# Moving batch 1's residual, norm and query projection behind more row maxima in a decoder layer

### Which function is being tuned?

```python
x = x + attn(layernorm(x))              # 8 heads, 2 key heads, window 32, a sink
q = layernorm(x)                        # then, with 16 heads of width 8:
qh, kh, vh = heads(q @ Wq.T), heads(ctx @ Wk.T), heads(ctx @ Wv.T)
p = softmax(einsum('bhqd,bhkd->bhqk', qh, kh) / sqrt(8))
x = x + merge(einsum('bhqk,bhkd->bhqd', p, vh)) @ Wo.T
x = x + ffn(layernorm(x))               # router, top 2 of 8, gate and up, down
```

### Which lines change?

Batch 1's residual with its moments (residual1) moves from step 0 to step 3 of VectorE's list, behind row maxima 2 and 3, and its normalisation from step 1 to step 4, behind row maximum 4. The turn of the normalised tile (xn2) moves from step 4 to step 6 and the queries (q2) from step 5 to step 8, on all engines; at step 6 the first unit's maxima now use bank 7 ahead of both. On Pool the split of unit 0's maxima moves ahead of the inverse deviation (rstd) of batch 1.

```diff
-        X1_STEP = 0
-
-        BACKGROUND = {4: ("xn2", 1), 5: ("q2", 1), 28: ("o2T", 0), 29: ("y2", 0), 32: ("xn3", 0), 33: ("router", 0), 36: ("cwT", 0), 37: ("bias", 0)}
+        X1_STEP = 3
+
+        BACKGROUND = {6: ("xn2", 1), 8: ("q2", 1), 28: ("o2T", 0), 29: ("y2", 0), 32: ("xn3", 0), 33: ("router", 0), 36: ("cwT", 0), 37: ("bias", 0)}
...
                 if k == 1:
                     split_keys1()
+                    split_max(pool, 0)
                 if k == 2:
-                    for u in range(UNITS - 1):
+                    for u in range(1, UNITS - 1):
                         split_max(pool, u)
```

### What did one profiled run look like?

One profiled execution on the slowest core, in us unless ns is written; L12 is line 12 of the kernel. 1 busy time (PEld: TensorE's weight loads), 2 busy tenths in 40 slices (PEclk: granted clock), 3 DMA queues, 4 the chain that ended last, 5 costly groups with the idle time before them and its releaser, 6 DMA issues.

```text
span 151.2 us, 3157 instructions
## 1 busy us (share of the span) xinstructions
PE 123.3 (81%) x1108; PEld 75.6 (50%) x1108; DVE 119.8 (79%) x303; ACT 80.3 (53%) x176; POOL 44.0 (29%) x85
## 2 busy tenths in 40 slices
PE   0199798646155999999998997999999996899962
PEld 0065487232011443443443543456787895788851
DVE  6533977779797989899999377564789998999973
ACT  3021822751030778888987678695455652655610
POOL 8260001007220122022021214244444562554530
PEclk9999999999855589999999999999999999999999
DMA  4999304846421751000000000000000000010001
GB/s 130 330 362 341 94 4 66 173 83 100 87 58 23 153 87 27 11 0 9 4 0 7 4 4 0 0 4 0 4 0 0 0 4 0 0 35 2 0 4 35
DMA packets 8255, 8.49 MB, mean 56 GB/s; under 512 B 808, under 2 KB 6320, under 8 KB 8240
## 3 DMA queue, kind: packets, MB, share of 16 engines
q1 hardware_dynamic: 7952, 7.47, 20.7%
q10 hardware_dynamic: 288, 0.82, 1.7%
HBM read 4.75 MB, written 0.26 MB: 33 GB/s over the span
## 4 chain that ended last, share of the span: by engine, by line
PE 50%; DVE 31%; issue 5%; ACT 5%; POOL 4%; DMA 2%; DVEq 0%; POOLq 0%; ACTq 0%
PE ps L1014 10%; PE ps L971 7%; PE ps L987 6%; PE ps L1029 5%; DVE m L748 5%; PE ps L1048 4%; PE ps L1032 4%; DVE big L729 4%; DVE big L710 3%; DVE xbo L740 3%; DMA xs<-x 2%; PE ps L859 2%; DVE xn L533 2%; ACT big L482 2%; DVE big L713 1%
## 5 line engine op out<-in xcount | busy, mean ns | idle before, releaser
L748 DVE TENSOR_REDUCE m<-ps 128x2 f32<-128x1024 f32 x32 | 38.1, 1222 | 3.5 <-PE ps L971 3.0
L457 ACT ACTIVATE pT<-ps 128x512 f32<-128x512 f32 x64 | 34.8, 598 | 7.8 <-PE ps L987 7.5
L313 POOL TENSOR_TENSOR big<-big 128x256 f32<-128x256 f32 x32 | 25.0, 781 | 33.4 <-DVE big L713 33.4
L971 PE MATMUL ps<-kst,qst 64*128 64x512 bf16 x64 | 20.4, 438 | 6.3 <-DVE m L748 5.2
L1029 PE MATMUL ps<-xnT,wexp 128*128 128x256 f32 x64 | 20.3, 398 | 1.7 <-DVE big L710 1.7
L987 PE MATMUL ps<-qst,kst 64*128 64x256 bf16 x128 | 20.8, 285 | 0.9 <-ACT pT L457 0.8
L1014 PE MATMUL ps<-pT,vaug 128*32 128x256 f32 x256 | 20.9, 399 | 0.0
L482 ACT ACTIVATE big<-ps,bup 128x256 f32<-128x256 f32 x32 | 15.0, 468 | 10.7 <-PE ps L1032 10.4
L486 ACT ACTIVATE big<-big 128x256 f32<-128x256 f32 x32 | 13.2, 414 | 11.7 <-DVE big L710 11.0
L1032 PE MATMUL ps<-xnT,wexp 128*128 128x256 f32 x64 | 19.0, 379 | 0.0
L1048 PE MATMUL ps<-wexp,big 128*128 128x128 f32 x128 | 17.2, 279 | 1.3 <-DVE xbo L740 1.3
(11 more groups left out here) (128 smaller groups left out, 146.5 us busy)
## 6 DMA issues: line engine op xcount, KB each, us to landing
wexp<-gu SPq DMA_DIRECT2D x1, 2048.0 KB, 11.3
kst<-kparts SPq DMA_DIRECT2D x16, 128.0 KB, 3.2
qst<-qparts SPq DMA_DIRECT2D x16, 64.0 KB, 2.4
ctx_sb<-ctxT ACTq DMA_DIRECT2D x1, 512.0 KB, 4.7
w<-pack SPq DMA_DIRECT2D x1, 412.0 KB, 5.5
w<-pack ACTq DMA_DIRECT2D x1, 290.0 KB, 3.4
xs<-x SPq DMA_DIRECT2D x2, 128.0 KB, 4.3
out<-xbo SPq DMA_DIRECT2D x2, 128.0 KB, 1.8
```

The lines of the kernel that those rows point to most:

```text
L313: nc.gpsimd.tensor_tensor(gu3[:, n % 2, :], g1[:, n % 2, :], u3[:, n % 2, :], ALU.mult).then_inc(gu3_ready, 1)
L457: nc.scalar.activation(pT2[:, g % RING, 1 - k:4:2, :], psb(4 + k).rearrange("p (j q) -> p j q", j=2), ACT.Exp, scale=float(HD2) ** -0.5).t ...
L748: nc.vector.tensor_reduce(m2[:, qt, 2 * pair:2 * pair + 2], ps[:, s2_bank(g):s2_bank(g) + 2, :], AX.X, ALU.max, negate=True).then_inc(m2_r ...
L971: last = mm(psb(s2_bank(g) + s), qst[half, pair, b, qt * P:(qt + 1) * P], kst[half, pair, b * SK:(b + 1) * SK], start=True, stop=True)
```

### What were the times without the change?

| | before |
|---|---|
| time, median of 3 | 153.17 us (152.77 to 153.98) |
| profiled execution, own time | 153.06 us |
| its span | 151.2 us |
| TensorE busy | 123.3 us, 81% |
| VectorE busy | 119.8 us, 79% |
| ScalarE busy | 80.3 us, 53% |
| GpSimd busy | 44.0 us, 29% |
| chain that ended last | PE 50%, DVE 31%, issue 5%, ACT 5%, POOL 4%, DMA 2% |

### What was predicted before the run?

VectorE was taken to set the pace: 10.7 + 1.5 + 0.6 + 1.4 make 14.2 us to row maximum 9, gaining 1.6 to 1.8 us less some 0.15, then kept; likeliest 151.5 us, range 150.6 to 152.7.

### Faster or slower?

The edit saved 1.4% of the run time.

| | before | after |
|---|---|---|
| time, median | 153.49 us (152.77 to 153.98, 4 runs) | 151.20 us (150.56 to 151.58, 4 runs) |
| ratio | | 0.9856, 95% interval 0.9828 to 0.9885 |
| profiled execution, own time | 153.06 us | 150.56 us |
| its span | 151.2 us | 148.7 us |

The kernel is 1.4% faster, by 2.2 us according to the ratio (1.8 to 2.6 us by its interval). The median of before has one run more than the 153.17 us of the table ahead of the prediction.

A forecast was written before the change was run, and what follows sets the result against it.

The forecast's parts named there:

- VectorE sets the pace and two idle times can go.: VectorE before steady state: the 0.80 us wait before batch 1's norm and 1.03 us before row maximum 6 should go.
- Pool begins the inverse deviation only after splitting keys.: Batch 1's norm waits 0.80 us for the inverse deviation, 0.69 us on Pool, begun only after splitting keys until 38.16 us.
- The sum up to row maximum 9.: VectorE from 34.42 us: 10.7, 1.5, 0.6 and 1.4 make 14.2 us; row maximum 9 starts near 48.7, not 50.30.
- The 0.15 us put down for a wait for row scores 2: VectorE's early row maxima: some 0.15 us of wait for row scores 2, taken off the 1.6 to 1.8 us gain.
- From there on both kernels run the same steps, so the lead is kept.: From row maximum 9 to the end: same steps, about 1.4 us each, form the chain, so the start's lead should be kept.
- 151.5 us: Whole kernel: the likeliest time forecast, range 150.6 to 152.7 us; chance 0.55 of being faster by over 1%.
- The small losses expected where the slow clock lasts longer: TensorE: small losses expected where its slow clock lasts longer; no size given.
- The danger named, a query chain that is not covered at step 8.: Step 8, next to first key heads: 2.9 us exposed against 1.8 recovered, about 154.3 us; slower by over 1%: chance 0.07.

### Why was the prediction right?

Each step has one row maximum on VectorE; row maximum 9 is the first behind the split of batch 1's queries. The main cause of the gain is that VectorE, which sets the pace up to there, no longer waits for two things: 0.80 us for Pool's inverse deviation ahead of batch 1's normalisation, and 1.03 us for row scores that stood in TensorE's list behind the query projection. Row maximum 9 begins 13.58 us after the first one where it began 15.88 us after it. Waits of VectorE, 34 to 60 us, in the kernel before (total us, times, longest):

```profile
DVE m L748 <- PE ps L971: 1.8, 4, 1.0
DVE xn L533 <- POOL rstd L361: 0.8, 1, 0.8
```

and in the changed kernel:

```profile
DVE m L749 <- PE ps L972: 1.1, 3, 0.6
```

These waits fall from 2.6 to 1.1 us. None of the 1.1 us lies ahead of row maximum 9, and the 2.30 us of lead up to there can be told from start to start: from the residual to the normalisation 0.99 us less (2.31 to 1.32), from the query split to the next row maximum 1.10 us less (2.37 to 1.27), and the nine row maxima 0.20 us less (10.68 to 10.48), most of it a third wait, 0.18 us before row maximum 9. The first two are somewhat more than the waits in brackets, 0.80 and 1.03 us, since an operation that has to wait also loses the overlap of some 0.1 us with the one ahead of it, and the operation that writes the variance took 0.17 us in place of 0.25. Behind row maximum 9 TensorE takes over the pace (busy 5.00 of 5.00 us from 49 to 54 us) and the waits of VectorE grow from 0.6 to 1.1 us. From the first row maximum to that of batch 1 the stretch shrinks from 25.55 to 23.69 us, by 1.86 us. The medians differ by 2.29 us; the rest lies ahead of the first row maximum or in the spread of executions.

- **"VectorE sets the pace and two idle times can go."** Right. With the queries' move alone the kernel took 152.03 us and still waited 0.81 us for the inverse deviation; with both moves it took 151.20 us. The difference, 0.83 us, is the size of that wait.
- **"Pool begins the inverse deviation only after splitting keys."** True in order, but not what made the wait. Before, the key split ended at 38.16 us and the variance that the inverse deviation needs was written by 38.18 us; Pool began at 38.26 us. The keys thus held it up by less than 0.1 us. The 0.80 us are the way from VectorE to Pool and back, 0.69 us of it Pool's operation, and what covers it is row maximum 4 between the moments and the normalisation: the inverse deviation now runs under it, from 39.92 to 40.61 us.
- **The sum up to row maximum 9.** It was put at 14.2 us after the first row maximum, and measured 13.58. Taken from start to start it divides into nine row maxima 10.48 us (10.7 forecast), residual and moments 1.32 (1.5), normalise 0.51 (0.6) and query split 1.27 (1.4). Every term was somewhat large, because operations that follow each other without a wait overlap in the record by some 0.1 us: a row maximum is listed as 1.22 us, and the next operation starts 1.14 us after it. The gain up to there was thus 2.30 us where 1.6 to 1.8 us were forecast. The 0.15 us put down for a wait for row scores 2 were under 0.1 us in this trace (four row maxima in 4.64 us from start to start); with unit 0's split put back behind the inverse deviation they were 0.31 us, in a trace whose TensorE clock fell earlier.
- **"From there on both kernels run the same steps, so the lead is kept."** Nearly. 0.44 us are lost between row maxima 9 and 16: TensorE now reaches the second unit's maxima at step 10 while bank 7 of PSUM, which the turned tiles, the queries and the maxima use in turn, still waits for the query split, and then works through the first key heads at a granted clock that is still low (0.50 until 51.5 us).

```profile
47.51 0.39 PE L923 MATMUL ps<-msk,nmq 128*32 128x128 bf16 x2 [0.89 <-DVE qparts L646]
```

  With the queries one step earlier 0.30 us of these 0.44 us came back in the trace (151.02 us against 151.20 us in the median, not a clear difference), so the wait for bank 7 is likely the larger part. From row maximum 16 to the end both take 91.2 us, so the rest is kept to the end. The two errors, too small a gain first and no loss later, offset each other; that 151.5 us came so close to the 151.20 us measured is in part luck. The small losses expected where the slow clock lasts longer cannot be told apart: the low clock lasted about 13.6 us in both traces.
- **The danger named, a query chain that is not covered at step 8.** It did not come, but by little: ScalarE's copy of the queries ended at 46.08 us and VectorE came free at 46.01, so row maxima 7 and 8 cover the chain up to the split all but some 0.1 us, and it has no slack. The chain that ended last runs through it:

```profile
43.89 0.61 PE ps L972 x2
44.50 1.16 PE ps L920 x2
45.67 0.02 issue
45.69 0.39 ACT qparts L426
46.08 0.02 issue
46.10 0.44 DVE big L643
```

- **What the prediction did not say: the two moves are not independent.** With the norm later but the queries still ahead of the first unit's maxima, the kernel took 154.64 us, 0.8% more than before. The wait for the inverse deviation was gone, and 1.39 us before row maximum 5 and 0.34 us before the query split stood in its place, beside the old 1.03 us, since TensorE waited 3.50 us for the normalised tile with runnable row scores behind it. The queries' move, by contrast, pays alone (152.03 us). Pool's new order, the third part, gave nothing that the time shows: without it the kernel took 151.23 us.

### What carries over to other kernels?

When one engine sets the pace, list what it waits for in the stretch and move each producer chain behind work whose operands are there already. Moving the front of a chain later while its rear stays where it is can cost more than it brings, since an operation that stays early in an in-order list stalls everything behind it (here VectorE lost 1.39 and 0.34 us for the 0.80 us removed, and the kernel took 154.64 us); the rear alone could be moved (152.03 us). Check the covered chain's slack afterwards (none here: it came some 0.1 us late), and look at the next use of whatever it hands over, such as a shared bank, for what it gives back. Compare two traces from a mark ahead of the change to marks behind it: this separates the change from what differs ahead of it, here 0.63 us in code that is the same.

### What did the runs show of the hardware?

The four runs of the changed kernel lie 1 us apart, 150.56 to 151.58 us, and their mean granted TensorE clock from 0.932 to 0.954; the slowest has the lowest clock, the fastest the highest. The kernel with the queries at step 7 spreads as widely, 149.99 to 151.65 us, with 0.954 in each of its four runs, so the clock is not the whole of it.

The granted clock fell from 1.00 to 0.50 at different moments in these traces: between 40.0 and 40.5 us before, between 37.5 and 38.0 us after, and between 35.5 and 36.0 us with Pool's old order. The row scores ahead of row maxima 2 and 3 (four matmuls) took 0.87 us in the first two and 1.03 us in the third, and only there row maximum 2 waited, 0.31 us. With the norm's part alone (clock down between 36.0 and 36.5 us) they took 1.05 us and the wait was 0.27 us. With the queries' part alone they took 1.03 us too, but there, as before, the residual stands between row maxima 1 and 2 and no wait is seen. So the new place of the residual leaves row maximum 2 open to some 0.3 us, depending on when the clock falls.

The view by stretches (behind the five engines stand granted clock, DMA share and GB/s) gives for the kernel before

```profile
49.00:54.00 5.00, 4.88 (x31) 1.90 (x33) 4.67 (x4) 3.47 (x7) 0.79 (x4) 0.51 0.73 141
```

and for the changed one

```profile
49.00:54.00 5.00, 5.00 (x46) 1.90 (x46) 4.34 (x4) 3.77 (x8) 0.79 (x4) 0.74 0.56 89
```

The clock comes back to 2.4 GHz (a key-head matmul takes 0.39 us a pair again instead of 0.60) near 51.6 us after the change, near 53.9 us before, and so with the lead of the steps themselves: from the first key heads on TensorE was busy in both, but for 0.89 us in front of the second unit's maxima after the change. The low clock lasted about 13.6 us in both (from 40.2 and 38.0 us on, read from stretches of half a microsecond). That the earlier return gave a lead beyond that of the rows is not seen: from row maximum 9 on the changed kernel gave back 0.44 us.
